# TensorE's branch over the general attention path, moved from the end of the feed-forward code to the middle of it

**Trace summary.** How to read it: one execution, slowest core, us unless ns; L and a number is a source line. 1 busy time by engine, 2 the same in 40 slices (tenths; PEclk the granted TensorE clock), 3 DMA queues, 4 the chain that set the end, 5 groups by cost and what they waited for, 6 DMA issues and landing times.

```text
span 93.0 us, 2120 instructions; the slowest of 8 cores (90.4 to 93.0 us)
## 1 busy us (share of the span) xinstructions
PE 84.1 (91%) x747; PEld 68.3 (73%) x747; DVE 61.1 (66%) x150; ACT 43.4 (47%) x158; POOL 36.1 (39%) x54
## 2 busy tenths in 40 slices
PE   5996689999999899999999879999999999999910
PEld 5895589896356454736378769989899999999900
DVE  0006728004997998889627899989988877774530
ACT  5000005032994798907040836765456777576000
POOL 5001400000003300659670319888899855610400
PEclk9999999999999999999999999999999999999985
DMA  1999999999989983000000000000000000000133
GB/s 16 275 192 274 308 305 323 327 317 330 373 248 311 311 219 131 0 4 0 0 11 4 0 0 7 4 0 0 0 0 11 0 0 0 0 0 0 14 82 104
DMA packets 4047, 10.46 MB, mean 113 GB/s; under 512 B 428, under 2 KB 832, under 8 KB 3904
## 3 DMA queue, kind: packets, MB, share of 16 engines
q1 hardware_dynamic: 3812, 10.06, 36.6%
q10 hardware_dynamic: 220, 0.20, 0.7%
HBM read 9.86 MB, written 0.41 MB: 110 GB/s over the span
## 4 chain that ended last, share of the span: by engine, by line
PE 76%; DMA 9%; DVE 3%; SPq 3%; issue 2%; ACT 1%; DVEq 1%; POOL 1%; ACTq 0%
PE psum L1058 17%; PE psum L1024 12%; DMA ctx_wk_sb<-in_ctx_wk 9%; PE psum L915 8%; PE psum L872 8%; PE psum L921 7%; PE psum L835 6%; PE psum L824 3%; PE psum L887 3%; PE psum L1069 2%; PE psum L908 2%; PE psum L1040 2%; SPq L270 2%; PE psum L864 2%; PE psum L1075 1%
## 5 line engine op out<-in xcount | busy, mean ns | idle before, releaser
L1058 PE MATMUL psum<-hidden,wdn 128*128 128x200 f32 (+1 forms) x104 | 18.3, 320 | 0.1
L1058 PEld LDWEIGHTS psum<-hidden,wdn 128*128 128x128 f32 x104 | 15.7, 190 | 0.8 <-DVE hidden L735 0.7
L1024 PE MATMUL psum<-mT_lo,codes_up 128*128 128x200 f16 (+1 forms) x96 | 14.8, 235 | 0.0
L1024 PE MATMUL psum<-mT_hi,codes_up 128*128 128x200 f16 (+1 forms) x96 | 14.8, 235 | 0.0
L341 POOL TENSOR_SCALAR rwide<-rinv,coef_a 100x512 f32<-100x512 f32 x2 | 3.2, 1608 | 25.7 <-DVE rinv L608 25.7
L332 POOL TENSOR_TENSOR wdn<-codes_down,scale_dn 128x512 f32<-128x512 fp8e4 x11 | 12.4, 1138 | 1.7 <-DVE codes_down L585 1.0
L390 ACT ACTIVATE probs<-psum,nmax 100x96 f32<-100x96 f32 x32 | 10.3, 366 | 3.3 <-DVE nmax L603 3.3
L727 DVE SCALAR_TENSOR_TENSOR part_gate<-psum,scale,part_gate 128x200 f32<-128x200 f32 (+1 forms) x26 | 9.0, 389 | 3.8 <-ACT part_gate L473 3.8
L473 ACT ACTIVATE part_gate<-psum,scale 128x200 f32<-128x200 f32 (+1 forms) x26 | 8.9, 393 | 4.2 <-PE psum L1024 3.4
L1024 PEld LDWEIGHTS psum<-mT_lo,codes_up 128*128 128x128 fp8e4 x96 | 9.1, 98 | 0.7
L1024 PEld LDWEIGHTS psum<-mT_hi,codes_up 128*128 128x128 fp8e4 x96 | 9.2, 98 | 0.0
(11 more groups left out here) (94 smaller groups left out, 129.6 us busy)
## 6 DMA issues: line engine op xcount, KB each, us to landing
ctx_wk_sb<-in_ctx_wk SPq DMA_DIRECT2D x4, 352.0 KB, 7.8
scale_dn<-in_down_scales SPq DMA_DIRECT2D x1, 1408.0 KB, 21.9
wq_sb<-in_wq SPq DMA_DIRECT2D x2, 512.0 KB, 10.5
wv_sb<-in_wv SPq DMA_DIRECT2D x2, 512.0 KB, 11.6
wg_sb<-in_wg SPq DMA_DIRECT2D x1, 1024.0 KB, 16.9
wo_sb<-in_wo SPq DMA_DIRECT2D x1, 1024.0 KB, 18.9
codes_up<-in_up_words SPq DMA_DIRECT2D x1, 768.0 KB, 13.5
codes_down<-in_down_words SPq DMA_DIRECT2D x1, 704.0 KB, 18.4
```

The source lines that it names most:

```text
L1024: last = nc.tensor.matmul(product(step, i, k), code, mT[half][:, k, cols], start=half == HI, stop=half == LO)
L1058: last = nc.tensor.matmul(to, wdn[:, c, 128 * j:128 * j + 128], hidden[:, step % RING, cols], start=start and j % 2 == 0, stop=step in LAS ...
```

**Old kernel.**

- time, median of 3 runs: 94.02 us (93.87 to 94.48)
- profiled execution: its own time: 94.84 us
- profiled execution: span of its slowest core: 93.0 us
- spans of the eight cores: 90.4 to 93.0 us
- TensorE (PE) busy: 84.1 us, 91% of the span, 747 matmul instructions
- VectorE (DVE), ScalarE (ACT), GpSimd (POOL) busy: 61.1, 43.4, 36.1 us
- chain that ended last: PE 76%, DMA 9%, DVE 3%

**Task.**

```python
x = x + tanh(g_xattn[0]) * xattn(layernorm(x), ctx_2048, mask, norm_w, wq, wk, wv, wo, wg)
x = x + tanh(g_ffn[0]) * ffn(layernorm(x), gate_up_packed, gate_up_scales, down_packed, down_scales)

# xattn: h = rmsnorm(x); out = softmax(mask(q k^T)) v; return sigmoid(h @ wg.T) * (out @ wo.T)
# ffn (1408 hidden units, dequantized weights):
gate, up = split(x @ w_gu.T)
y = (silu(gate) * up) @ w_down.T
return y / sqrt(mean(y * y) + eps)
```

**Patch.** The feed-forward function of TensorE is split. The two lone steps stay in each arm of the branch; the filler matmuls, the turning of the second batch's tokens, the remaining steps and the end are emitted once, behind the branch. So the short path leaves its arm, and TensorE passes over the general path's code, between the lone steps and the filler. The instructions that work and their order stay as they are, and no other engine's program is touched.

```diff
--- before.py
+++ after.py
@@ -61,7 +61,6 @@
 
 SCALED_BEFORE = (2, 4)
 
-NORM2_AT = 1
 HALF = D // 2
 
 
@@ -1076,27 +1075,30 @@
                 if blocks[-1] == KT - 1:
                     last.then_inc(s_ssq, 1)
 
+            def feed_forward_of_first_batch():
+                pe.wait_ge(s_mtlo, 1)
+
+                pe.wait_ge(s_g, B)
+                pe.wait_ge(s_u, 1)
+                for step in range(ALONE):
+                    pe.wait_ge(s_up, STEPS[step][0] + 1)
+                    for i in range(2):
+                        products(step, i)
+
             def feed_forward():
-                for step, (t, batches) in enumerate(STEPS):
-                    if step == 0:
-                        pe.wait_ge(s_mtlo, 1)
-
-                        pe.wait_ge(s_g, B)
-                        pe.wait_ge(s_u, 1)
-                    pe.wait_ge(s_up, t + 1)
+                keep_warm(WARM_NORM, bank[6])
+
+                pe.wait_ge(s_u, 3)
+                for half in range(2):
+                    turn_norm2(1, NORM2_BANKS[half], range(2 * half, 2 * half + 2), 2 + half)
+                for step in range(ALONE, len(STEPS)):
+                    pe.wait_ge(s_up, STEPS[step][0] + 1)
                     if step == ALONE:
                         products_hi_first(step)
                     else:
                         for i in range(2):
                             products(step, i)
-                    if step == NORM2_AT:
-                        keep_warm(WARM_NORM, bank[6])
-
-                        pe.wait_ge(s_u, 3)
-                        for half in range(2):
-                            turn_norm2(1, NORM2_BANKS[half], range(2 * half, 2 * half + 2), 2 + half)
-                    if step >= LAG:
-                        down(step - LAG)
+                    down(step - LAG)
                 down(len(STEPS) - 2)
                 down(len(STEPS) - 1)
                 place_free(PLACES.index(("sums",)))
@@ -1145,11 +1147,13 @@
                 turn_norm2(0, TURNED2, range(KT), 1)
                 pe.wait_ge(s_oT, 2)
                 project_out_halves(1)
-                feed_forward()
+                feed_forward_of_first_batch()
             with pe.Else():
                 queries()
                 general_attention()
-                feed_forward()
+                feed_forward_of_first_batch()
+            feed_forward()
+
 
 
 INPUTS = ("first", "ctx_wk", "ctx_full", "mask", "wq", "wv", "wo", "wg",
```

**Outcome.** Run time went up by 2.7%.

The changed kernel is slower: its time is 1.0274 times that of the kernel before (95% interval 1.022 to 1.0329). With 93.87 us before (median of 7 runs) that is 96.4 us, 2.6 us more. The median of all seven runs of the changed kernel, 98.09 us, is higher because four of them were slowed further on some cores, most of these at a lower clock, and the ratio leaves those four out.

What follows compares the result with a forecast made beforehand. TensorE was taken as the limit nearly throughout, with 0.54 us of slack near the branch. 94.0 + 2.1 (jump) - 0.54 (hidden in the wait) = 95.6 us, range 93.8 to 97.4 us; slower by over 1%: 0.65.

Steps and rivals of the forecast that it cites:

- That the branch's cost lands on the chain, less the wait it hides in: Ahead of TensorE's filler: turning of the second batch's tokens, and about equally the end, delayed by jump cost less 0.54 us.
- That nothing is given back: At TensorE's end, done long before the stores: moving the old kernel's jump away from there returns nothing.
- The size of the jump's cost: TensorE's jump between lone steps and filler: instructions come from memory, about 2.1 us, between bounds 0.58 and 3.5 us.
- The granted clock: On TensorE: a longer idle stretch could lower the clock and push to the upper end; no size given.
- The sum: Whole kernel: 94.0 us plus 2.1 us jump less 0.54 us hidden in the wait gives 95.6 us.
- The rival by which TensorE's jump is as cheap as VectorE's: At TensorE's branch: jump at most 0.58 us, hidden in the 0.54 us wait, time stays 94.0 us; within 1%: 0.30.

**Why the prediction was right, and which of its terms were off.**

The main cause of the slowdown is shown: TensorE's taken branch goes over a long stretch of code to a target that is not at hand, and TensorE stands idle for 2.36 to 2.70 us. With the queries and the general attention left out of the skipped arm, and the branch at the same place, the idle stretch vanished and the time was that of the kernel before (ratio 0.9995, 0.9948 to 1.0042, against 1.0274 with them). That TensorE waits there for a block of instructions from memory is read from the DMA traffic: a lone burst of some 16 KB stands at the start of the idle stretch, and none where little code is skipped. On three of eight cores the idle stretch also cost the full clock.

- **That the branch's cost lands on the chain, less the wait it hides in.** The forecast was that the turning of the second batch's tokens comes late by the jump's cost less 0.54 us, because the 1.39 us of filler still run behind the jump. It held on the five cores of the changed kernel that kept their clock: with 2.36 to 2.70 us idle, the products of both batches come 1.8 to 2.2 us later than before, which is the idle stretch less the 0.53 us wait. Without the filler behind the jump the products came only 0.7 to 1.2 us late, and the ratio fell from 1.0274 to 1.0168.
- **That nothing is given back.** The forecast said that the kernel before has its own jump at the very end, where TensorE is done long before the stores, and that moving it away returns nothing. Up to the last row of the chain nothing comes back: from the first product of both batches it takes 34.33 us, against 34.25 us before. Behind that row the step failed. From there to the end of the span the kernel before takes 3.1 to 3.8 us on seven cores and 2.6 us on one, the changed kernel 2.4 to 2.6 us on all eight, on average 0.8 us less. The tail goes with the place of the branch: the kernel before without its filler takes 2.9 to 3.6 us, and all four other kernels with the branch in the middle, also the one that skips little code, 2.4 to 2.6 us on each core. How a jump behind the last matmul draws out the tail was not tried. These are traces of one execution each; the time of the kernel that skips little code (ratio 0.9995, not under 0.9948) does not show a gain as large as 0.8 us.
- **The size of the jump's cost.** It was put at 2.1 us, as an estimate between VectorE's far jump (at most 0.58 us) and a round trip with memory at the end (3.5 us with its payload). It measured 2.36 to 2.70 us, so this term was 0.3 to 0.6 us short. That it came so near is in part luck: neither bound measures a jump of TensorE, and the 3.5 us are from the tail that turned out to be drawn out in the kernel before. On core 7 of the changed kernel the DMA shows a burst of about 16 KB between 50.0 and 50.5 us, as the lone steps end at 50.2 us, and the first matmul behind the jump starts at 52.55 us.
- **The granted clock.** It stood outside the sum, only as something that might push towards the upper end. This term was missing: on three of eight cores the clock fell from 1.00 to 0.50 of full speed (2.4 to 1.2 GHz) at the end of the idle stretch, which added 0.57, 0.70 and 1.28 us on those cores (lateness less the part of the jump that doesn't hide: 2.42 - 1.85, 2.81 - 2.11, 3.13 - 1.85). The time is that of the slowest of eight cores, so it takes one such core to lift it. In the kernel before, the filler left out and nothing else changed, an idle stretch of 1.76 us was enough for two of eight cores to lose the clock, and the time rose by 0.85% (0.32 to 1.38%) with the turning exactly on time; on those two cores the rest of the chain took 35.22 us instead of 34.27 us.
- **The sum.** Forecast 94.0 + 2.1 - 0.54 = 95.6 us; measured 93.87 x 1.0274 = 96.4 us. On the slowest core of the profiled execution the jump less the wait and the clock make the products 2.38 - 0.53 + 1.28 = 3.1 us late, and the shorter tail gives back 3.47 - 2.55 = 0.9 us, which leaves 2.2 us; the ratio, over several executions in which other cores lose the clock, gives 2.6 us. Two terms were too low or left out, the jump and the clock, and one that was put at nothing goes the other way; that the sum came within 0.8 us owes something to this.
- **The rival by which TensorE's jump is as cheap as VectorE's.** It fell for this code, but it is true of a short skip: over 32 source matmuls instead of 465 the same branch cost nothing. Why VectorE's jump over its own general path stayed under 0.58 us was not tried; the length of the skipped code is the obvious difference, and no more than argued.

Two rivals were refuted on the way. A taken branch does not by itself empty TensorE's queue at a price. And the cost does not grow with the length of what is skipped: over 257 source matmuls the ratio was 1.047, over 297 it was 1.025, over 465 1.027. As these runs are read, the length decides whether the target is still at hand, and where in its block it lies. Over 257 matmuls TensorE ran out a second time, for 0.4 to 1.8 us, after only 22 fillers and some transposes; 40 matmuls more in the arm that is never taken moved the target, and the second stretch was gone on every core.

The Trainium skill, "Runtime: NRT & Kernel Launch", section "Instruction fetch mechanics", says that instructions are refilled in blocks of 16 KiB, one after the other, and that a taken branch to a target outside what is held forces a transfer before execution can go on. The bursts of 33 GB/s for 0.5 us (16.5 KB) on core 7 of the changed kernel, one at the jump and one about 3 us behind it, agree with both.

Open: how far a jump may go before it costs. The runs only bracket it between 32 and 257 source matmuls, most of the latter in float32.

**What to carry to other kernels.**

A rarely taken arm costs time even when it is never run, if the arm that is taken has to jump over it in the middle of a busy stretch: here 2.4 to 2.7 us of TensorE. Emit the common code twice and put the end of the branch where the engine is done, as the kernel before does; a place where the engine waits for longer than the jump should do as well, but was not tried. The end of the program is cheaper and not quite free: with the branch there the traces show 0.8 us more between the chain's last row and the end of the span. Filler behind such a jump adds its own time to the path (without it the ratio went from 1.027 to 1.017), and idle stretches of 1.76 to 2.98 us cost TensorE's full clock on two to seven of the eight cores. In a timeline, idle time put down to "issue" with a lone burst of some 16 KB in the DMA column at its start is the mark of such a jump.

**What the runs showed of the hardware that was not expected.**

- The code that is skipped can cost twice. With part of the unused arm left out TensorE waited 2.4 to 2.8 us at the jump and, after 22 fillers and some transposes, 0.4 to 1.8 us again, read as the wait for the next block; 40 unused matmuls took the second wait away and the ratio from 1.047 to 1.025.
- A jump at the very end of TensorE's program goes with a longer tail (how was not tried). With it there, 15 of 16 cores in two kernels take 2.9 to 3.8 us from the chain's last row to the end of the span; with the branch in the middle, all 40 cores of five kernels take 2.4 to 2.6 us.
- An idle stretch of 1.76 us was enough for the clock to fall on two of eight cores, while another core kept its full clock through 2.70 us. Where the fall comes, the 22 fillers took up to 2.53 us instead of 1.40 us.
